# Masked scores that stay in PSUM, row maxima subtracted by TensorE, bias products behind the key projection, and first gate weights split by GpSimd alone

## The chip, the cores and the metric

The kernel runs on the 8 cores of one Trainium2 chip, four on each die. Every core computes 256 of the 2,048 tokens from start to end and talks to no other. The metric is the device time of one execution in microseconds, which the slowest core sets. Five engines work side by side on a core: TensorE (PE, with its weight loads as PEld), VectorE (DVE), ScalarE (ACT), GpSimd (POOL) and SyncE (SP), which issues nearly all transfers. Each takes its own instructions in program order and waits on semaphores that the others raise.

## The reference, cut to what matters

Four residual blocks follow each other, each behind a layer norm: cross attention, a mixture of 32 experts with a shared one, a second cross attention, and a mixture of 8 experts of which 4 can be picked. The change touches the first attention and the gate weights of the first mixture.

```python
q, k, v = x @ wq.T + wq_b, ctx @ wq.T + wq_b, ctx @ wq.T + wq_b   # one matrix for the three
scores = einsum('bqd,bkd->bqk', qh, kh) / sqrt(8)                 # 16 heads of 8, 32 keys
scores = where(mask, 0.0, scores)                                 # masked scores are 0, not -inf
attn = softmax(scores, axis=-1)
x = x + einsum('bqk,bkd->bqd', attn, vh) @ out_w.T + out_b
...
g = xf @ gate_up[:64].T; u = xf @ gate_up[64:].T                   # per expert, then silu(g) * u
```

## The kernel before

A core's 256 tokens are two tiles of 128 rows. The first attention packs its small heads so that a 128 by 128 product holds four groups of 32 tokens against four blocks of 32 keys. Its scores come in four units of 128 x 256 float32 (`UNITS`, two a tile), each in a PSUM bank of its own (`score_bank`, L344).

**Start.** TensorE runs filler products on zeros (`warm`, L395, 512 columns each unless a narrower bank is given), then the key projection (L407), three fillers, the first half of the spread keys (L414), four products that put the query bias into two banks (L422: a float32 product is issued as two instructions, so two products make four), the two transposes of the normalised rows (L428), the second half of the spread keys, and the query products (L438), which add to the biases. VectorE copies the transposes out (L957) and builds the blocked queries (L968). ScalarE builds the blocked keys (L768).

**Scores to probabilities.** TensorE writes a unit's scores with two products (L450). VectorE multiplies by a mask of zeros and ones into the SBUF tile `probs` (L978) and takes the maximum of each 32 keys (L983). GpSimd subtracts that maximum in place (L1288). ScalarE takes the exponential in place (L781). VectorE transposes 32 by 32 blocks (L997), all four units only behind the last maximum. TensorE then multiplies with the blocked values in 64 small products (L468), 32 a tile, each group of 16 waiting for its unit's transposes. Ahead of them in TensorE's order stand the first products of the attention's residual sum (L458 adds the input rows through an identity, L459 the output bias), which need only that the mask has left the two score banks that they reuse, and two fillers.

**Behind it.** VectorE divides by the denominators (L1009, L1011), TensorE transposes and projects (L475, L483), and a layer norm (L912 to L926, with the inverse deviation on GpSimd, L1263) leads to the first mixture, whose gate products begin at L527.

**Weight splits.** Each float32 weight w is used as two float16 parts, a high one (ScalarE, L752) and what is left (`split_low`, L311). On VectorE the low part is one instruction (L317), on GpSimd it is two, a scaling (L329) and a subtraction (L336). `LO_ENGINE` (L250) says which engine splits which chunk; the first layer's gate weights have four chunks, of which VectorE takes the third, between the attention's division and the layer norm (L1014). The order on every engine is written out by hand, and every wait is a semaphore count.

Of the kernel before, what the change touches and what calls it, by code (L numbers as in the profile page):

```python
# [15 lines left out]
P = 128  # L16
# [76 lines left out]
def build_program():  # L93
# [15 lines left out]
    with ExitStack() as stack:  # L109
        def sb(name, shape, dt=F32):  # L110
            return stack.enter_context(nc.sbuf_tensor(name, shape, dt))
# [58 lines left out]
        probs, probs_t = sb("probs", [P, TILES, 512]), sb("probs_t", [P, TILES, 512])  # L170
        row_max = sb("row_max", [P, TILES, 16])
        den_inv, o_rows, o_t = sb("den_inv", [P, TILES, 16]), sb("o_rows", [P, TILES, P]), sb("o_t", [P, TILES, P])
# [76 lines left out]

        LO_ENGINE = [["PPDP", "PPPP", ""], ["DDDPP", "DDDPP", "PPDDD"]]  # L250
        wlo_dve, wlo_pool = ([[sem(f"wlo_{e}{y}_{k}") if e in LO_ENGINE[y][k] else None for k in range(3)] for y in (0, 1)] for e in "DP")
# [142 lines left out]
        def _(pe):  # L394
# [11 lines left out]
            pe.wait_ge(ld_keys, 16)  # L406
            pe.matmul(m_ps[:, 0, 0:CTX0], wq_t, ctx0_t, start=True, stop=True).then_inc(kp_mm, 1)  # L407
            warm(3)

# [7 lines left out]
            spread_keys(0)  # L417
            pe.wait_ge(kp_done, 1)
            pe.wait_ge(ld_rows, 16)
            pe.wait_ge(pool_consts, 3)  # L420
            for t in range(TILES):
                pe.matmul(q_bank[t], rows_sb[:, 2 * P:3 * P], ones_row[:, 0:P], start=True, stop=False)  # L422

# [10 lines left out]
            turn_rows("q0", q_turn_bank)  # L434
            spread_keys(1)
            for t in range(TILES):
                pe.wait_ge(xnt_done["q0"], t + 1)
                pe.matmul(q_bank[t], wq_t, xn_t[:, t, :], start=False, stop=True).then_inc(query_mm, 1)  # L438
            warm(4, acc_ps[:, 0:TOK])


            for u in range(UNITS):
                t = u // 2
                pe.wait_ge(kblock_done, 4 * t + 4)
                pe.wait_ge(query_dve, t + 1)
                if u == 1:
                    pe.wait_ge(vkeys_done, 1)
                for i in (2 * (u % 2), 2 * (u % 2) + 1):
                    h = 4 * t + i
                    mm = pe.matmul(score_bank[u][:, i % 2 * P:(i % 2 + 1) * P], q_t[:, h, :, :].rearrange("p g l -> p (g l)"),  # L450
                                   kblock[:, h, :, :].rearrange("p c j -> p (c j)"), start=True, stop=True)
                mm.then_inc(score_mm, 1)


            pe.wait_ge(ld_first, 16)
            for t in range(TILES):
                pe.wait_ge(mask_done, t + 1)
                pe.matmul(xa_bank[t], ident, x_in[:, t, :], start=True, stop=False)  # L458
                pe.matmul(xa_bank[t], ones_row[:, 0:P], rows_sb[:, 0:P], start=False, stop=False)  # L459
            warm(2)  # L460
# [286 lines left out]
        def _(act):  # L747
# [14 lines left out]
            act.wait_ge(kp_mm, 1)  # L762
            act.activation(kp_t[:, :], m_ps[:, 0, 0:CTX0], ACT.Identity, bias=wq_b).then_inc(kp_done, 1)
            def key_blocks(half, parts):
# [13 lines left out]
            def exponentials(u):  # L778
                act.wait_ge(shift_done, u + 1)
                tile = probs[:, u // 2, unit_cols(u)]  # L780
                act.activation(tile, tile, ACT.Exp, scale=SCALE0).then_inc(exp_done, 1)  # L781

# [127 lines left out]
        def _(dve):  # L910
# [65 lines left out]
            def masked_scores(u):  # L976
                dve.wait_ge(score_mm, u + 1)
                dve.tensor_tensor(probs[:, u // 2, unit_cols(u)].rearrange("p (q n) -> p q n", q=2), score_bank[u].rearrange("p (q n) -> p q n", q=2),  # L978
                                  keep[:, :].unsqueeze(1).broadcast_to((P, 2, P)), ALU.mult).then_inc(mask_done, 1)

            def row_maxima(u):
                dve.wait_ge(mask_done, u + 1)
                dve.tensor_reduce(row_max[:, u // 2, 8 * (u % 2):8 * (u % 2) + 8], by_key(probs[:, u // 2, unit_cols(u)]), AX_X,  # L983
                                  ALU.max).then_inc(max_done, 1)

# [19 lines left out]
            for t in range(TILES):  # L1005
# [7 lines left out]
                                  inv.unsqueeze(3).broadcast_to((P, 4, 4, HD0)), ALU.mult).then_inc(o_done, 1)  # L1013
            split_low(dve, 0, 0, 2, wlo_dve)  # L1014

# [243 lines left out]
        def _(pool):  # L1259
# [24 lines left out]

            for u in range(UNITS):
                pool.wait_ge(max_done, u + 1)
                tile = probs[:, u // 2, unit_cols(u)].rearrange("p (r j) -> p r j", j=KEYS)
                pool.tensor_tensor(tile, tile, row_max[:, u // 2, 8 * (u % 2):8 * (u % 2) + 8].unsqueeze(2).broadcast_to((P, 8, KEYS)),  # L1288
                                   ALU.subtract).then_inc(shift_done, 1)

            pool.wait_ge(pool_consts, 4)
# [4 lines left out]
            split_low(pool, 0, 0, 0, wlo_pool)  # L1296
            scale_weights(pool, 0, 0, 1)
            inverse_sigma("f0")
            less_high(pool, 0, 0, 1, wlo_pool)

# [92 lines left out]
```

## Time and profile before

| | us |
|---|---|
| median of three runs | 89.92 |
| lowest and highest | 89.25, 90.38 |
| the profiled execution | 90.03 |
| its span on the slowest core | 88.5 |
| spans of all cores | 87.2 to 88.5 |
| busy: TensorE products, weight loads | 78.8, 58.7 |
| busy: VectorE, ScalarE, GpSimd | 59.3, 51.2, 54.1 |

The span runs from the first to the last instruction of a core; the execution's own time is 1.5 us longer. A busy TensorE is not a TensorE at its peak, as ends of products are modelled. Times in rows count from the span's start. A row's brackets hold the engine's idle time before it and what ended that.

### The profile page before, as it was taken

The page shows a single profiled execution, that of the slowest core. Times are in us where ns is not written, and L with a number is a line of the kernel's source. Part 1 is how long each engine was busy: PE and PEld are TensorE (multiplying, and loading weights), DVE is VectorE, ACT ScalarE, POOL GpSimd, SP SyncE. Part 2 cuts the span into 40 slices and gives each one's busy share as a digit, 9 for nine tenths or more (in the row PEclk, how much of TensorE's full clock was granted, in tenths as well). Part 3 has the DMA queues.
Part 4 walks back from the last instruction along what each step waited for, and adds up shares of the span by engine and source line. Part 5 has one row for each costly group of instructions (what it writes and reads, how often), then busy time and mean ns, then how long its engine had stood idle before and what let it go on. Part 6 is the DMA issues. An engine that isn't in the chain of part 4 may idle for free.

```text
span 88.4 us, 2332 instructions; the slowest of 8 cores (87.2 to 88.5 us)
## 1 busy us (share of the span) xinstructions
PE 78.8 (89%) x619; PEld 58.7 (66%) x619; DVE 59.3 (67%) x175; ACT 51.2 (58%) x110; POOL 54.1 (61%) x63
## 2 busy tenths in 40 slices
PE   2999894978998999999998999979998999999960
PEld 1447772732786878888786668735866877768940
DVE  2284969784577599889726298654679969975410
ACT  2317923477699899200077447895969395854400
POOL 6031357897999996895003035089999296899900
PEclk9999999999999999999999999999999999999999
DMA  0979998999997200890690000000000000000001
GB/s 9 259 193 242 299 315 279 334 316 324 331 349 296 93 0 0 265 386 13 189 438 26 0 0 0 0 0 7 0 0 4 0 11 0 0 0 0 7 0 59
DMA packets 3102, 11.14 MB, mean 126 GB/s; under 512 B 489, under 2 KB 1042, under 8 KB 2578
## 3 DMA queue, kind: packets, MB, share of 16 engines
q1 hardware_dynamic: 2946, 10.84, 37.3%
q10 hardware_dynamic: 144, 0.15, 0.6%
q8 instruction: 6, 0.10, 0.4%
q14 instruction: 6, 0.05, 0.2%
HBM read 10.86 MB, written 0.13 MB: 124 GB/s over the span
## 4 chain that ended last, share of the span: by engine, by line
PE 67%; DVE 13%; issue 9%; ACT 4%; POOL 2%; DVEq 1%; ACTq 0%; POOLq 0%
PE acc_ps L582 10%; PE up_ps L555 6%; PE acc_ps L398 5%; PE up_ps L557 5%; PE up_ps L556 5%; PE acc_ps L590 3%; PE acc_ps L592 2%; PE acc_ps L591 2%; PE up_ps L468 2%; PE m_ps L428 2%; PE m_ps L569 2%; DVE probs L978 2%; POOL rstd_f L1263 2%; PE up_ps L671 2%; PE gate_ps L527 2%
## 5 line engine op out<-in xcount | busy, mean ns | idle before, releaser
L329 POOL TENSOR_TENSOR w_raw<-w_raw,weight_scale 128x512 f32<-128x512 f32 (+1 forms) x13 | 15.2, 1173 | 0.8 <-ACT w1hi L752 0.8
L1307 POOL TENSOR_TENSOR hid_lo<-wkv_sb,hid_hi 128x512 f16<-128x512 f32 x10 | 12.1, 1237 | 3.0 <-ACT hid_hi L816 3.0
L1142 DVE SCALAR_TENSOR_TENSOR wkv_sb<-up_ps,silu 128x512 f32<-128x512 f32 (+1 forms) x12 | 7.8, 662 | 3.0 <-PE up_ps L557 3.0
L816 ACT ACTIVATE hid_hi<-wkv_sb 128x512 f16<-128x512 f32 x10 | 6.3, 628 | 5.5 <-DVE wkv_sb L1142 5.5
L582 PE MATMUL acc_ps<-wkv_sb,w_raw 128*128 128x256 f32 x38 | 9.5, 384 | 0.0
L336 POOL TENSOR_TENSOR w0lo<-w_raw,w0hi 128x512 f16<-128x512 f32 (+1 forms) x7 | 8.6, 1226 | 0.9
L398 PE MATMUL acc_ps<-zeros 128*128 128x512 f16 (+1 forms) x29 | 9.1, 442 | 0.0
L752 ACT ACTIVATE w1hi<-w_raw 128x512 f16<-128x512 f32 (+1 forms) x15 | 8.7, 646 | 0.0
L336 POOL TENSOR_TENSOR w1lo<-w_raw,w1hi 128x640 f16<-128x640 f32 (+1 forms) x6 | 8.2, 1364 | 0.9
L582 PEld LDWEIGHTS acc_ps<-wkv_sb,w_raw 128*128 128x128 f32 x38 | 6.7, 190 | 1.1 <-issue 0.3
L317 DVE SCALAR_TENSOR_TENSOR w1lo<-w_raw,w1hi 128x512 f16<-128x512 f32 x9 | 7.2, 819 | 0.0
L808 ACT ACTIVATE silu<-gate_ps 128x512 f32<-128x512 f32 (+1 forms) x11 | 6.2, 575 | 0.6 <-PE gate_ps L531 0.6
L555 PE MATMUL up_ps<-xchi,w1hi 128*128 128x256 f16 (+1 forms) x24 | 6.1, 277 | 0.5 <-DVE xclo L1237 0.3
L756 ACT ACT_TABLE_LOAD x4 | 5.1, 1283 | 1.6 <-POOL weight_scale L1270 1.5
L557 PE MATMUL up_ps<-xchi,w1lo 128*128 128x256 f16 (+1 forms) x24 | 6.0, 272 | 0.0
L556 PE MATMUL up_ps<-xclo,w1hi 128*128 128x256 f16 (+1 forms) x24 | 6.0, 272 | 0.0
L852 ACT ACTIVATE y_t<-acc_ps 128x128 f32<-128x128 f32 x2 | 0.4, 274 | 8.9 <-PE acc_ps L582 8.9
L591 PE MATMUL acc_ps<-hid_lo,w1hi 128*128 128x256 f16 x20 | 5.5, 272 | 0.0
L592 PE MATMUL acc_ps<-hid_hi,w1lo 128*128 128x256 f16 x20 | 5.5, 272 | 0.0
L590 PE MATMUL acc_ps<-hid_hi,w1hi 128*128 128x256 f16 x20 | 5.4, 272 | 0.0
L752 ACT ACTIVATE w0hi<-w_raw 128x512 f16<-128x512 f32 (+1 forms) x8 | 5.0, 657 | 0.1
L398 PEld LDWEIGHTS acc_ps<-zeros 128*128 128x128 f16 x29 | 3.3, 120 | 2.5 <-issue 1.4
(283 smaller groups left out, 217.8 us busy)
## 6 DMA issues: line engine op xcount, KB each, us to landing
w_raw<-w_gate SPq DMA_DIRECT2D x1, 1408.0 KB, 16.9
w_raw<-w_up SPq DMA_DIRECT2D x1, 1408.0 KB, 5.8
w_raw<-w_down SPq DMA_DIRECT2D x1, 1408.0 KB, 5.7
wkv_sb<-wkv SPq DMA_DIRECT2D x1, 1024.0 KB, 9.7
w_raw<-w_gate SPq DMA_DIRECT2D x3, 256.0 KB, 6.1
w_raw<-w_up SPq DMA_DIRECT2D x1, 576.0 KB, 11.3
w_raw<-w_down SPq DMA_DIRECT2D x1, 576.0 KB, 13.5
w_raw<-w_up SPq DMA_DIRECT2D x2, 256.0 KB, 11.8
```

Source lines behind the costliest of these rows:

```text
L329: engine.tensor_tensor(raw[:, cols], raw[:, cols], weight_scale[:, :].broadcast_to((P, cols.stop - cols.start)), ALU.mult).then_inc(scaled, 1)
L336: engine.tensor_tensor(lo[:, which, cols], raw[which][:, cols], hi[:, which, cols], ALU.subtract).then_inc(done[layer][which], 1)
L398: pe.matmul(bank, zeros[:, 0:P], zeros[:, 0:bank.shape[-1]], start=True, stop=True)
L555: pe.matmul(bank, hi[:, 1, cols], x_hi, start=True, stop=False)
L556: pe.matmul(bank, hi[:, 1, cols], x_lo, start=False, stop=False)
L557: mm = pe.matmul(bank, lo[:, 1, cols], x_hi, start=False, stop=True)
L582: mm = pe.matmul(acc_ps[:, 0:TOK], WEIGHTS[layer][0][2][:, s * P:(s + 1) * P], hid[:, n % RING, i * TOK:(i + 1) * TOK], start=(s == 0), st ...
L590: pe.matmul(acc_ps[:, 0:TOK], hi[:, 2, cols], hid_hi[:, r, tok], start=(s == 0), stop=False)
L591: pe.matmul(acc_ps[:, 0:TOK], hi[:, 2, cols], hid_lo[:, r, tok], start=False, stop=False)
L752: act.activation(hi[:, which, cols], raw[which][:, cols], ACT.Copy, scale=SW).then_inc(whi_done[layer][which], 1)
L1142: done = dve.scalar_tensor_tensor(hid[:, r, 0:w], factor, COMB * (SW if n in FLOAT_STEPS else 1.0), silu[:, step_of(n)[1], 0:w], op0=ALU.m ...
L1307: pool.tensor_tensor(hid_lo[:, n % RING, :], hid[:, n % RING, :], hid_hi[:, n % RING, :], ALU.subtract).then_inc(lo_done, 1)
```

## The change

Four edits, all in the first attention and around it. The mask is applied in place in PSUM and the maximum, negated, is read from there. TensorE adds the negated maxima to the bank with an identity product over 256 broadcast columns, in place of GpSimd's subtraction, and ScalarE takes the exponential from PSUM into `probs`. Since two of the score banks are thereby in use up to the exponential, the first products of the residual sum wait for it and move between and behind the subtractions. The second score product of a bank no longer starts the bank anew. The bias products of the query move directly behind the key projection, which gets another bank, and the fillers change in number. GpSimd splits all four chunks of the first gate weights, so that VectorE's one goes.

```diff
-        LO_ENGINE = [["PPDP", "PPPP", ""], ["DDDPP", "DDDPP", "PPDDD"]]
+        LO_ENGINE = [["PPPP", "PPPP", ""], ["DDDPP", "DDDPP", "PPDDD"]]
...
             pe.wait_ge(ld_keys, 16)
-            pe.matmul(m_ps[:, 0, 0:CTX0], wq_t, ctx0_t, start=True, stop=True).then_inc(kp_mm, 1)
-            warm(3)
+            pe.matmul(m_ps[:, 1, 0:CTX0], wq_t, ctx0_t, start=True, stop=True).then_inc(kp_mm, 1)
+            pe.wait_ge(ld_rows, 16)
+            pe.wait_ge(pool_consts, 3)
+            for t in range(TILES):
+                pe.matmul(q_bank[t], rows_sb[:, 2 * P:3 * P], ones_row[:, 0:P], start=True, stop=False)
+            warm(2)
             pe.wait_ge(spread_done, 1)
...
             spread_keys(0)
-            pe.wait_ge(kp_done, 1)
-            pe.wait_ge(ld_rows, 16)
-            pe.wait_ge(pool_consts, 3)
-            for t in range(TILES):
-                pe.matmul(q_bank[t], rows_sb[:, 2 * P:3 * P], ones_row[:, 0:P], start=True, stop=False)
...
             spread_keys(1)
+            pe.wait_ge(kp_done, 1)
             for t in range(TILES):
                 pe.wait_ge(xnt_done["q0"], t + 1)
                 pe.matmul(q_bank[t], wq_t, xn_t[:, t, :], start=False, stop=True).then_inc(query_mm, 1)
-            warm(4, acc_ps[:, 0:TOK])
+            warm(2)
...
-                                   kblock[:, h, :, :].rearrange("p c j -> p (c j)"), start=True, stop=True)
+                                   kblock[:, h, :, :].rearrange("p c j -> p (c j)"), start=(i % 2 == 0), stop=True, skip_group_check=True)
                 mm.then_inc(score_mm, 1)
-            pe.wait_ge(ld_first, 16)
-            for t in range(TILES):
-                pe.wait_ge(mask_done, t + 1)
+            def less_max(u):
+
+                pe.wait_ge(max_done, u + 1)
+                pe.matmul(score_bank[u], ident, less_row_max[:, u // 2, 8 * (u % 2):8 * (u % 2) + 8].unsqueeze(2).broadcast_to((P, 8, KEYS)),
+                          start=False, stop=True, skip_group_check=True).then_inc(shift_done, 1)
+
+            def rows_ahead(t):
+                pe.wait_ge(exp_done, t + 1)
                 pe.matmul(xa_bank[t], ident, x_in[:, t, :], start=True, stop=False)
                 pe.matmul(xa_bank[t], ones_row[:, 0:P], rows_sb[:, 0:P], start=False, stop=False)
+
+            pe.wait_ge(ld_first, 16)
+            for u in range(3):
+                warm(1)
+                less_max(u)
+            rows_ahead(0)
+            less_max(3)
+            rows_ahead(1)
             warm(2)
...
             def exponentials(u):
                 act.wait_ge(shift_done, u + 1)
-                tile = probs[:, u // 2, unit_cols(u)]
-                act.activation(tile, tile, ACT.Exp, scale=SCALE0).then_inc(exp_done, 1)
+                act.activation(probs[:, u // 2, unit_cols(u)], score_bank[u], ACT.Exp, scale=SCALE0).then_inc(exp_done, 1)
...
             def masked_scores(u):
                 dve.wait_ge(score_mm, u + 1)
-                dve.tensor_tensor(probs[:, u // 2, unit_cols(u)].rearrange("p (q n) -> p q n", q=2), score_bank[u].rearrange("p (q n) -> p q n", q=2),
+                tile = score_bank[u].rearrange("p (q n) -> p q n", q=2)
+                dve.tensor_tensor(tile, tile,
                                   keep[:, :].unsqueeze(1).broadcast_to((P, 2, P)), ALU.mult).then_inc(mask_done, 1)
...
-                dve.tensor_reduce(row_max[:, u // 2, 8 * (u % 2):8 * (u % 2) + 8], by_key(probs[:, u // 2, unit_cols(u)]), AX_X,
-                                  ALU.max).then_inc(max_done, 1)
+                dve.tensor_reduce(less_row_max[:, u // 2, 8 * (u % 2):8 * (u % 2) + 8], by_key(score_bank[u]), AX_X, ALU.max,
+                                  negate=True).then_inc(max_done, 1)
...
-            split_low(dve, 0, 0, 2, wlo_dve)
...
-            for u in range(UNITS):
-                pool.wait_ge(max_done, u + 1)
-                tile = probs[:, u // 2, unit_cols(u)].rearrange("p (r j) -> p r j", j=KEYS)
-                pool.tensor_tensor(tile, tile, row_max[:, u // 2, 8 * (u % 2):8 * (u % 2) + 8].unsqueeze(2).broadcast_to((P, 8, KEYS)),
-                                   ALU.subtract).then_inc(shift_done, 1)
-
...
             split_low(pool, 0, 0, 0, wlo_pool)
-            scale_weights(pool, 0, 0, 1)
+            split_low(pool, 0, 0, 1, wlo_pool)
+            scale_weights(pool, 0, 0, 2)
             inverse_sigma("f0")
-            less_high(pool, 0, 0, 1, wlo_pool)
+            less_high(pool, 0, 0, 2, wlo_pool)
```

## Rows read from the trace of the kernel before

**Rows 1.** Spans of the cores and their mean granted clock, three of eight.
```profile
core 0: 88.5 us, clock 0.961
core 1: 88.5 us, clock 1.000
...
core 5: 87.2 us, clock 1.000
```

**Rows 2.** Chain that ended last, core 0, in time: start, length, what, count.
```profile
14.69 2.40 PE up_ps L468 x64
...
41.62 4.01 PE acc_ps L582 x18
```

**Rows 3.** Timeline of TensorE, core 5: start, length, line, operation.
```profile
14.68 2.04 PE L468 MATMUL up_ps<-vblock,probs_t 128*32 128x36 f32 x64 [1.19 <-DVE probs_t L997]
```

**Rows 4.** Timeline of TensorE, core 1: early fillers and value products.
```profile
4.83 1.44 PE L398 MATMUL acc_ps<-zeros 128*128 128x512 f16 x3
...
16.03 2.05 PE L468 MATMUL up_ps<-vblock,probs_t 128*32 128x36 f32 x64 [1.20 <-DVE probs_t L997]
```

**Rows 5.** Busy us by stretch, core 0: PE, PEld, DVE, ACT, POOL, PEclk, DMA, GB/s.
```profile
13.00:15.00 2.00, 0.80 (x15) 0.35 (x15) 1.90 (x6) 0.83 (x2) 1.52 (x4) 1.00 0.91 252
15.00:17.00 2.00, 2.00 (x60) 1.92 (x54) 1.34 (x5) 1.04 (x2) 1.71 (x4) 0.55 0.98 276
...
19.00:21.00 2.00, 2.00 (x11) 0.62 (x10) 1.13 (x5) 1.97 (x4) 0.51 (x2) 0.50 0.97 350
```

**Rows 6.** The same view of core 5, one stretch.
```profile
13.00:15.00 2.00, 0.81 (x16) 0.35 (x16) 1.90 (x6) 0.83 (x2) 1.52 (x4) 1.00 0.89 298
```

**Rows 7.** Timeline of VectorE, core 0: first copy, maxima, one mask, next layer norm.
```profile
7.62 0.29 DVE L957 COPY xn_t<-m_ps 128x128 f32<-128x128 f32 x1
...
10.78 0.42 DVE L983 TENSOR_REDUCE row_max<-probs 128x8 f32<-128x256 f32 x1
11.11 0.41 DVE L978 TENSOR_TENSOR probs<-gate_ps,keep 128x256 f32<-128x256 f32 x1
12.06 0.42 DVE L983 TENSOR_REDUCE row_max<-probs 128x8 f32<-128x256 f32 x1 [0.53 <-DVE probs L978]
...
12.91 0.42 DVE L983 TENSOR_REDUCE row_max<-probs 128x8 f32<-128x256 f32 x1
...
13.77 0.42 DVE L983 TENSOR_REDUCE row_max<-probs 128x8 f32<-128x256 f32 x1
...
19.11 0.30 DVE L912 BATCH_NORM_STATS2 bn_f<-gate_ps 128x6 f32<-128x128 f32 x1 [0.68 <-PE gate_ps L483]
```

**Rows 8.** Timeline of GpSimd, core 0: two subtractions and the first weight scaling.
```profile
11.34 0.62 POOL L1288 TENSOR_TENSOR probs<-probs,row_max 128x256 f32<-128x256 f32 x1 [0.22 <-DVE row_max L983]
12.62 0.62 POOL L1288 TENSOR_TENSOR probs<-probs,row_max 128x256 f32<-128x256 f32 x1 [0.66 <-DVE row_max L983]
...
15.54 1.04 POOL L329 TENSOR_TENSOR w_raw<-w_raw,weight_scale 128x512 f32<-128x512 f32 x1
```

**Rows 9.** Timeline of TensorE, core 0: biases, first transpose, residual groups, fillers.
```profile
6.54 0.48 PE L422 MATMUL m_ps<-ones_row,rows_sb 1*128 1x128 f32 x2
...
7.18 0.33 PE L428 MATMUL m_ps<-late_sb,xn_q 128*128 128x128 f32 x1
...
11.32 0.39 PE L458 MATMUL gate_ps<-first_sb,late_sb 128*128 128x128 f32 x2
...
12.05 0.49 PE L458 MATMUL gate_ps<-first_sb,late_sb 128*128 128x128 f32 x2
...
12.88 0.60 PE L398 MATMUL acc_ps<-zeros 128*128 128x512 f16 x2
```

**Rows 10.** VectorE groups by shape, core 0: busy us, mean ns, idle before.
```profile
L1066 DVE TENSOR_REDUCE group_best<-m_ps 128x16 f32<-128x64 f32 x1 | 0.2, 225 | 0.1
...
L1093 DVE TENSOR_REDUCE weight_sum<-picked 128x2 f32<-128x66 f32 x1 | 0.2, 222 | 0.1
```

More of the change, by code:

```diff
@@ L170, in build_program @@
         probs, probs_t = sb("probs", [P, TILES, 512]), sb("probs_t", [P, TILES, 512])
-        row_max = sb("row_max", [P, TILES, 16])
+        less_row_max = sb("less_row_max", [P, TILES, 16])
         den_inv, o_rows, o_t = sb("den_inv", [P, TILES, 16]), sb("o_rows", [P, TILES, P]), sb("o_t", [P, TILES, P])
@@ L762, in _ @@
             act.wait_ge(kp_mm, 1)
-            act.activation(kp_t[:, :], m_ps[:, 0, 0:CTX0], ACT.Identity, bias=wq_b).then_inc(kp_done, 1)
+            act.activation(kp_t[:, :], m_ps[:, 1, 0:CTX0], ACT.Identity, bias=wq_b).then_inc(kp_done, 1)
             def key_blocks(half, parts):
```

## The prediction

> **What bounds the kernel now.** I read the cores first: the metric is the slowest one, and cores 0 and 1 tie at 88.5 us while core 5 needs 87.2 [rows 1]. Then the chain of waits: from 14.69 us it runs through TensorE's 64 value products [rows 2], and what precedes them is VectorE alternating masks and maxima with almost no gap [rows 7]. So the stage that the change rewrites, from about 10 to 17 us, lies on the path, first on VectorE and then on TensorE.
>
> Is a delay there passed on to the end? Cores 5 and 1 answer it. Their value products start at 14.68 and at 16.03 us [rows 3, 4] and take the same 2.04 and 2.05 us; their spans are 87.2 and 88.5 us [rows 1]. 1.35 us late in attention is 1.3 us late at the end: I price each microsecond before or in the value products at one microsecond of time.
>
> The cores differ through TensorE's clock. Core 1 began at the low level (1.2 GHz), its three early filler products taking 1.44 us [rows 4]. Core 0 had the high level (2.4 GHz) between 13 and 15 us and then fell: granted 0.55 between 15 and 17 us, 0.50 between 19 and 21 [rows 5], after TensorE had worked only 0.80 of the 2 us before. Its 64 products took 2.40 us [rows 2]. Core 5 worked 0.81 of the same 2 us and kept 1.00 [rows 6]. So core 0's loss is chance in part; it comes to about 88.5 - 87.2 = 1.3 us, as both cores reach the value products at 14.69 and 14.68.
>
> The profiled execution took 90.03 us for its span of 88.5, 0.11 above the median of three runs, 89.92. I sum against 90.03 and take 0.1 off at the end.
>
> **The first scores.** The four bias products move ahead of the key products. They held up the transposes: they start at 6.54, the first transpose at 7.18 us [rows 9], and VectorE copies its result at 7.62 [rows 7]. One filler of three goes as well, at the low clock a third of 1.44 = 0.48 us [rows 4]. Against that stands a new wait: TensorE now waits for the loaded row of biases ahead of two fillers, the key products and the transposes. No row shows when that row lands, only that it was there by 6.54 us. If it came that late, two fillers (0.45) would follow the biases and the transposes would stand 0.6 us or so later than now. Bounds: -0.5 and +0.6. I take 0, near the middle, since nothing tells which.
>
> **Masks and maxima.** They stay on VectorE, eight instructions, now with PSUM on both sides. The nearest rows are two small reductions, 225 ns from PSUM and 222 ns from SBUF [rows 10], and the mask, which reads PSUM already, costs 0.41 against the SBUF maximum's 0.42 [rows 7]. I take 0; with eight times up to 0.02 the end is +0.15.
>
> The second maximum starts 0.53 us late: its mask ends at 11.52, it starts at 12.06 [rows 7]. GpSimd's first subtraction runs from 11.34 to 11.96 [rows 8], so it could be in the way, and then this time comes back. But the third maximum starts at 12.91, on time, in the middle of the second subtraction (12.62 to 13.24) [rows 7, 8]. So I keep the 0.53 in the sum; its other end is -0.47, as some 0.06 of it remain between any mask and maximum.
>
> The Trainium skill (SBUF — State Buffer, Who interferes with whom) says that a VectorE reduction on this chip does not contend with GpSimd for SBUF. By that rule the stall stays and the gain is 0; by contention it would be 0.47 us. The third maximum agrees with the rule.
>
> **The subtraction moves from GpSimd to TensorE.** On GpSimd it was 0.62 us, 0.14 behind the maximum (11.20 to 11.34) [rows 7, 8]. On TensorE it is one float32 product of 256 columns, which is issued as two; eighteen instructions of that shape (L582) took 4.01 us, 0.223 each [rows 2], so 0.45 us and a drain. That alone is a tie. What isn't a tie is the queue: TensorE takes its work in program order, and the change puts things between the last maximum and the value products.
>
> Before, the two groups of four products that start the residual (L458, L459) ran at 11.32 and 12.05 with the fillers following at 12.88 [rows 9]: 0.73 and 0.83 us, at a time when TensorE waited anyway. Now the first group stands behind the third subtraction, the last subtraction behind that group, and the second group and two fillers (0.45) behind the last subtraction. From the end of the third maximum: 0.14 to the start, 0.45 subtraction, 0.73 residual, 0.45 last subtraction, 0.73 residual, 0.45 fillers = 2.95 us. The last maximum ends 0.86 after the third (12.91 to 13.77) [rows 7], so the value products start 2.09 us behind it. Before: 14.19 to 14.69 = 0.50. **+1.59 us.** If TensorE caught up with the last maximum, only 0.14 + 0.45 + 0.73 + 0.45 = 1.77 would lie behind it: +1.27. With both residual groups at 0.83 it is +1.79. The 64 products take their 2.04 us wherever they start, and the last transposed probabilities, which come through the last subtraction, are there before the last quarter of them is reached, so nothing is won back.
>
> **GpSimd's splits.** Freed of four subtractions, GpSimd starts its weight splits behind the gate tables at about 11.7 instead of 15.54 [rows 8], and takes over the third chunk from VectorE. VectorE did that chunk in the gap in which it then waited 0.68 us for TensorE at 19.11 [rows 7], so its removal gives 0. GpSimd's added pair of instructions (1.04 us and about as much again) falls into the time it has won. It reaches the next shared point, the inverse deviation after attention, without being late: cost 0, and if that cover went, the pair's 2.1 us would stand in front of it.
>
> **Sum:** 90.03 + 0 + 0 + 1.59 + 0 = 91.6, less the 0.1 to the median: **91.5 us.** With the unknowns at their ends, 91.5 - 0.5 - 0.47 - 0.32 = 90.2 and 91.5 + 0.6 + 0.15 + 0.2 = 92.45.
>
> **Rivals.** A, the stall goes with GpSimd's subtractions: -0.47, 91.0 us. For it: the second maximum starts 0.10 behind the end of the subtraction. Against it: the third.
>
> B, on the other side, the clock holds. The place is TensorE between 13 and 15 us, which idled before [rows 5]; the new subtractions, residual groups and fillers fill it, so a core like 0 keeps 2.4 GHz through the value products and gets 1.3 us back. That decides the result only if no core like 1, late for another reason, is left to set the time, and if the order on TensorE costs less than the 1.3. With the low end of the path (+1.27), the stall gone (-0.47) and the clock back (-1.3) it gives 91.5 - 1.59 + 1.27 - 0.47 - 1.3 = 89.4 us, faster than before. Core 1 at 88.5 speaks against it.
> The Trainium skill (TensorE: Matmul & The Clock Gate, Why this matters for your kernels) says to keep TensorE supplied, since idle stretches between bursts send it back to its low level. By that rule core 0 keeps its clock here; core 5, which idled as long and kept it, only half agrees.
>
> C, the clock is lost early. The change takes one full-width filler out of the start and puts four products with a single row each in front of the others. A core like 5 that stays low into the scores becomes like core 1 (+1.35, from 87.2 to 88.5, which alone moves no maximum over the cores). A core like 1 that stays low into the value products pays up to core 0's 1.3; I take 0.9, as only part of that stretch would be hit: 91.5 + 0.9 = 92.4 us, slower by over 2%.
>
> D, the early order brings its full 0.5 on the slow cores: 91.0, no other sign than A.
>
> **Chances.** The forecast 0.45, A and D together 0.27, B 0.12, C 0.16. What this measurement can tell from no change is about 2%: below 88.1 is faster, above 91.7 slower. Slower: most of C (0.13) and a third of the forecast (0.14), 0.27. Faster by over 2%: 0.03, as even B stops at 89.4. Within: 0.70. The range runs from 89.8, which leaves out half of B, to 92.4, which leaves out the upper part of C.
>
> **What would show it.** The value products (L468) start about 2.1 us behind the end of the last maximum instead of 0.50, and the releaser of TensorE there is its own queue, not the transposed probabilities. The last subtraction waits for the residual group, not for the maximum. The second maximum is late by 0.53 still, or the stall has gone. The first transpose stands before 7.18 us or behind it. GpSimd's first split starts near 12 us with nothing waiting for it. The prediction is wrong if the value products start as soon as the transposed probabilities allow, or if cores end within 0.5 us of now with that start 1.6 us later.

## The result, and the profile after

The changed kernel takes **92.44 us** (median of four runs, 92.11 to 92.91) against 90.15 for the kernel before in the same comparison: a ratio of 1.029, 95% interval 1.019 to 1.039. It is slower. The forecast was 91.5 with a range up to 92.4; the time lies 0.04 us above that range and almost a microsecond above the forecast.

The profiled execution took 92.11 us, the lowest of the four, for a span of 90.5. The cores first, as in [rows 1]:

```profile
core 0: 88.5 us, clock 1.000
core 1: 89.6 us, clock 1.000
...
core 5: 89.9 us, clock 1.000
...
core 7: 90.5 us, clock 1.000
```

Core 0, one of the two slowest before, is now the quickest, and all others lie over 89.5. To see where the time went I cut every core's span at five marks that both traces have: the first transpose, the end of the last maximum, the first and the last value product, and the first gate product of the mixture. Worked out from the starts in the two traces, for the slowest cores (core 1 before, core 7 after) and as the median of the eight:

| stretch (us) | before, core 1 | after, core 7 | before, median | after, median |
|---|---|---|---|---|
| start to first transpose | 7.89 | 8.19 | 7.18 | 7.32 |
| to the end of the last maximum | 7.64 | 7.43 | 7.00 | 7.58 |
| to the first value product | 0.50 | 2.31 | 0.50 | 2.31 |
| to the last value product | 1.85 | 1.39 | 1.85 | 1.39 |
| to the first gate product | 6.09 | 6.10 | 6.09 | 6.10 |
| to the end | 64.52 | 65.06 | 64.58 | 65.09 |

Between the slowest cores that is +0.08 in the first two lines together, +1.81, -0.46, +0.01 and +0.54: 1.98 us, the difference of the spans (88.5 and 90.5). Three lines carry it.

**The queue of TensorE.** Its timeline on core 0, which answers [rows 9] and the value products of [rows 2] (start, length, line, operation):

```profile
12.88 0.67 PE L457 MATMUL m_ps<-less_row_max,late_sb 128*128 128x256 f32 x2
13.39 0.38 PE L462 MATMUL gate_ps<-first_sb,late_sb 128*128 128x128 f32 x2
13.70 0.48 PE L463 MATMUL gate_ps<-rows_sb,ones_row 1*128 1x128 f32 x2
14.11 0.70 PE L457 MATMUL m_ps<-less_row_max,late_sb 128*128 128x256 f32 x2
14.65 0.38 PE L462 MATMUL gate_ps<-first_sb,late_sb 128*128 128x128 f32 x2
14.96 0.48 PE L463 MATMUL gate_ps<-rows_sb,ones_row 1*128 1x128 f32 x2
15.38 0.61 PE L398 MATMUL acc_ps<-zeros 128*128 128x512 f16 x2
15.91 1.59 PE L480 MATMUL up_ps<-vblock,probs_t 128*32 128x36 f32 x64
```

No row has a bracket: from 12.88 us TensorE never waits. Read the starts as a ladder: subtraction 0.51, residual group 0.72, subtraction 0.54, residual group 0.73, fillers 0.53. The 64 value products, which were paced by VectorE's transposes and took 2.05 [rows 4], now find all of them done and take 1.59.

**VectorE's maxima.** The second one is late as in [rows 7], with no subtraction left on GpSimd. VectorE on core 0, the second mask, the second maximum and the last one:

```profile
10.51 0.42 DVE L990 TENSOR_TENSOR gate_ps<-gate_ps,keep 128x256 f32<-128x256 f32 x1
11.44 0.42 DVE L995 TENSOR_REDUCE less_row_max<-gate_ps 128x8 f32<-128x256 f32 x1 [0.51 <-DVE gate_ps L990]
...
13.18 0.42 DVE L995 TENSOR_REDUCE less_row_max<-m_ps 128x8 f32<-128x256 f32 x1
```

**The tail.** The half microsecond behind the first gate products sits at one place, the second mixture's first products with the weighted tokens, which wait for the low parts of these (`xclo`). With TensorE's products of core 5 before and core 7 after laid side by side in order, from the first gate product on, they keep step to 0.1 us up to there and stand 0.51 apart from there on. VectorE and GpSimd at that place, core 7 of the changed kernel and then core 5 of the kernel before:

```profile
69.29 1.00 DVE L1248 SCALAR_TENSOR_TENSOR xclo<-weighted,xchi 128x256 f16<-128x256 f32 x1 [0.63 <-ACT xchi L901]
68.97 1.03 POOL L329 TENSOR_TENSOR w_raw<-w_raw,weight_scale 128x512 f32<-128x512 f32 x1
```
```profile
66.15 0.43 DVE L1237 SCALAR_TENSOR_TENSOR xclo<-weighted,xchi 128x256 f16<-128x256 f32 x1 [0.15 <-ACT xchi L890]
66.18 1.29 POOL L329 TENSOR_TENSOR w_raw<-w_raw,weight_scale 128x512 f32<-128x512 f32 x1
```

Before, VectorE starts 0.03 us ahead of GpSimd's scaling and takes 0.43; after, it starts behind it and takes 1.00. The bracket puts its idle 0.63 down to ScalarE, but ScalarE's instruction had ended 0.45 earlier (it starts at 68.42 and takes 0.417, so 68.84). Nothing that the trace shows held VectorE for the rest.

In many runs of the experiments below, and of the kernel before beside them, some cores ran the middle of the kernel at a lower granted clock, so whole times and ratios are given only where enough runs were free of it, and elsewhere stretches of the table that lie before that part or come from undisturbed cores (mean granted clock over 0.95), and the median span of all undisturbed cores in all runs of a kernel. By that last measure the kernel before has 87.8 us, or 87.6 in the last comparison, and the changed kernel 89.7.

### The profile page after: what moved, and what is told of

It is laid out like the page before. It is cut to its first block, busy times and chain, and to the rows that moved or that the text cites. A ratio compares the mean times of both kernels' runs of the same rounds, so it can differ in the third digit from the quotient of the medians.

```text
span 90.5 us, 2345 instructions; the slowest of 8 cores (88.5 to 90.5 us)
## 1 busy us (share of the span) xinstructions
PE 81.5 (90%) x627; PEld 60.9 (67%) x627; DVE 58.1 (64%) x174; ACT 50.9 (56%) x110; POOL 53.3 (59%) x61
## 4 chain that ended last, share of the span: by engine, by line
PE 67%; DVE 11%; issue 8%; DMA 4%; ACT 3%; POOL 2%; SPq 1%; DVEq 1%; POOLq 0%; ACTq 0%
PE acc_ps L594 9%; PE up_ps L567 6%; PE up_ps L569 5%; PE up_ps L568 5%; DMA rows_sb<-rows 4%; PE acc_ps L602 2%; PE acc_ps L604 2%; PE acc_ps L603 2%; PE acc_ps L398 2%; PE m_ps L581 2%; PE m_ps L427 2%; POOL rstd_f L1274 2%; PE up_ps L683 2%; PE gate_ps L539 2%; PE m_ps L457 1%
## 5 line engine op out<-in xcount | busy, mean ns | idle before, releaser
L329 POOL TENSOR_TENSOR w_raw<-w_raw,weight_scale 128x512 f32<-128x512 f32 (+1 forms) x14 | 15.8, 1130 | 0.8 <-ACT w1hi L764 0.8
L336 POOL TENSOR_TENSOR w0lo<-w_raw,w0hi 128x512 f16<-128x512 f32 (+1 forms) x8 | 9.7, 1216 | 1.0
L398 PE MATMUL acc_ps<-zeros 128*128 128x512 f16 x29 | 9.8, 448 | 0.0
L1274 POOL TENSOR_TENSOR rstd_f<-var_eps_f,minus_half 128x2 f32<-128x2 f32 x2 | 1.4, 690 | 7.8 <-DVE var_eps_f L933 7.8
```

What stands on the lines that cost most here:

```text
L329: engine.tensor_tensor(raw[:, cols], raw[:, cols], weight_scale[:, :].broadcast_to((P, cols.stop - cols.start)), ALU.mult).then_inc(scaled, 1)
L336: engine.tensor_tensor(lo[:, which, cols], raw[which][:, cols], hi[:, which, cols], ALU.subtract).then_inc(done[layer][which], 1)
L398: pe.matmul(bank, zeros[:, 0:P], zeros[:, 0:bank.shape[-1]], start=True, stop=True)
```

## Theories

**N, the number.** I counted VectorE's instructions in the trace, waits included. After 6 us only two in the changed kernel start over 0.25 us after both their own wait is met and the instruction ahead has ended: the 60th, which is the second maximum (0.45), and the 316th, which is that `xclo` (0.40), 256 apart. The kernel before has the 60th at the same maximum (0.47). Its 316th is the second `weighted`, two instructions ahead of the first `xclo`, as it has two instructions more ahead of it (the wait and the split of the third weight chunk): it too is issued about 0.4 us after its wait, but the first `weighted` is running meanwhile, so only 0.03 us of it shows. By N, the removed split moved a late start from a covered place to an open one.

The Trainium skill (Runtime: NRT & Kernel Launch, Instruction fetch mechanics) says that an engine's instructions are fetched in blocks of 256, and that the cost of crossing into the next one is mostly hidden. The distance of 256 agrees. A late start, by these traces, is one of 0.40 to 0.47 us, and it was hidden at one of the four places counted. What VectorE waits for there, no row names: the experiments test the count, and that the fetch is the reason is not shown.

**Rivals of N:** the maximum is late for what it is; the tail is GpSimd's price for the third chunk.

**F, the front,** and **Q, the queue,** for the other lines of the table, stand with their experiments.

## Experiments on VectorE's late starts

**One more memset, kernel before.**

```diff
             dve.memset(comb_pair[:, :, 2 * E0:], 0.0).then_inc(dve_consts, 1)
+            dve.memset(spare[:, 0:1], 0.0)
```

> The kernel before with one more tiny memset early on VectorE (its result is not used). Theory N (number): VectorE starts its 60th and its 316th instruction of the trace, waits counted, some 0.4 us late, whatever they are, 256 apart; in the kernel before the 60th is the second maximum. With one more instruction the 60th is the wait ahead of that maximum and is fetched while the mask still runs: the second maximum starts within 0.1 us of its mask's end, the way from the first transpose to the last maximum's end is 0.45 shorter on a core at the high clock (7.01 before, so 6.55), and the time falls by 0.45 us (ratio 0.995). From the first gate product to the end stays at 64.5 to 64.6. Rival W (work): the stall comes from what the instructions are or from GpSimd's subtraction beside it; then the second maximum is 0.53 late still and the ratio is 1.000.

VectorE on core 3, the second mask and the second maximum, and GpSimd's first subtraction:

```profile
11.00 0.41 DVE L980 TENSOR_TENSOR probs<-gate_ps,keep 128x256 f32<-128x256 f32 x1
11.51 0.42 DVE L985 TENSOR_REDUCE row_max<-probs 128x8 f32<-128x256 f32 x1
11.22 0.61 POOL L1290 TENSOR_TENSOR probs<-probs,row_max 128x256 f32<-128x256 f32 x1 [0.22 <-DVE row_max L985]
```

The gap is 0.10 on all eight cores, and from the first transpose to the last maximum's end it is 6.58 instead of 7.00. The median span falls from 87.8 to 87.2. N holds; GpSimd's subtraction now runs beside the maximum (11.22 to 11.83), so it was not in the way. One part of the expectation missed: the tail stays at 64.5 on two of the four undisturbed cores and is 65.1 on the other two, where GpSimd's scaling starts 0.07 us ahead of `xclo`, as on two cores of the kernel before (last section).

**The same memset, changed kernel** (`after_plus_one`).

> The changed kernel with the same one memset early on VectorE. Theory N: both late starts are hidden, the 60th instruction being a wait under a running mask and the 316th a wait under a running product with the weights of the second mixture. The last maximum ends 0.45 earlier behind the first transpose, and from the first gate product to the end it is 64.6 us as in the kernel before instead of 65.08: 0.9 us less than the changed kernel in all, 91.5 us, ratio to the kernel before about 1.018. Rival W: as the changed kernel, 92.4 us, ratio 1.029, the tail at 65.08.

The second maximum is late by 0.12, the tail is 64.51 on the median of six cores instead of 65.09, and the median span falls from 89.7 to 89.1, by 0.6 of the 0.9 us expected. Both late starts went with one idle instruction.

**Two memsets in the place of the removed split, changed kernel.**

```diff
                                   inv.unsqueeze(3).broadcast_to((P, 4, 4, HD0)), ALU.mult).then_inc(o_done, 1)
+            dve.memset(spare[:, 0:1], 0.0)
+            dve.memset(spare[:, 1:2], 0.0)
```

> The changed kernel with two tiny memsets on VectorE where the split of the third chunk stood (they stand for the wait and the instruction that went). Theory N: the second maximum is 0.5 late still, but the 316th instruction is again the second weighting, hidden behind the first, so from the first gate product to the end it is 64.6 instead of 65.08: 0.5 us less than the changed kernel, 91.9 us. Rival G (GpSimd doing the third chunk costs the half microsecond): 65.08 still, 92.4 us.

The second maximum is 0.51 late still, the tail 64.50. VectorE and GpSimd at `xclo`, core 1:

```profile
68.15 0.42 DVE L1251 SCALAR_TENSOR_TENSOR xclo<-weighted,xchi 128x256 f16<-128x256 f32 x1
68.18 1.29 POOL L330 TENSOR_TENSOR w_raw<-w_raw,weight_scale 128x512 f32<-128x512 f32 x1
```

VectorE is ahead again, and 0.42 long. GpSimd still does all four chunks here, so it is the count on VectorE, not GpSimd's added work, that sets the tail. The median span is 89.2.

**The weight splits alone, kernel before** (the lists of `LO_ENGINE`, VectorE's split and GpSimd's order, as in the change).

> The kernel before with the edit of the weight splits alone (GpSimd does all four chunks of the first gate weights, GpSimd still subtracts the maxima). Theory N: VectorE has two instructions fewer ahead of the second mixture, so its 316th falls on the first product of the low token parts, which starts 0.4 late: from the first gate product to the end 65.1 instead of 64.5 to 64.6, nothing else moves: +0.5 us, ratio 1.006. The prediction's own step says 0: 64.5 to 64.6, ratio 1.000. Rival G: the tail's half microsecond comes from GpSimd's extra pair of instructions (2.1 us), which with the subtractions still on GpSimd has no cover: then it is longer here than in the changed kernel, up to 2 us, and it is late before the first gate products or in the first mixture, not in the second.

The tail of theory N came, 65.13 (median of six undisturbed cores; 65.1 was expected), and so did the late gate products of rival G, which the expectation by N had left out: the stretch to the first gate product is 7.20 instead of 6.09, and N has no part in that. GpSimd and VectorE on core 3:

```profile
20.32 1.04 POOL L329 TENSOR_TENSOR w_raw<-w_raw,weight_scale 128x512 f32<-128x512 f32 x1
21.32 0.69 POOL L1262 TENSOR_TENSOR rstd_f<-var_eps_f,minus_half 128x2 f32<-128x2 f32 x1
```
```profile
22.12 0.73 DVE L926 TENSOR_SCALAR xn_f<-gate_ps,mv_f,rstd_f 128x128 f32<-128x128 f32 x2 [1.73 <-POOL rstd_f L1262]
```

With the subtractions still on GpSimd, its third scaling stands in front of the inverse deviation, and VectorE waits 1.73 us for that. In the changed kernel the scaling ends at 17.48 and GpSimd idles 3.32 us before the same instruction (core 0): there the cover is real. The edit of the splits needs that of the subtractions.

## Experiments on the front and on the queue

**The old start in the changed kernel** (biases, fillers, bank of the key projection).

> The changed kernel with the start as before: bias products between the spread keys and the transposes, the key projection in its old bank, three fillers behind it and four narrow ones behind the query products. Theory F (front): the early bias products cost the slow cores time, three of the eight cores waited up to 0.82 us for the loaded row of biases, and five had the low clock through the scores; undone, no core waits for that row, the first transpose stands between 7.06 and 7.9 us on all cores instead of 6.4 to 8.2, and from it to the last maximum's end it is 7.0 to 7.2 us on most cores instead of 7.4 to 8.3; the value products of the slowest undisturbed core start about 1 us earlier than the changed kernel's 17.9. Rival (the prediction's step, 0): the value products of the median core start as late as in the changed kernel, 17.3 us.

The first transposes stand between 7.01 and 7.37 and the way to the last maximum is 7.06 on seven cores. The last maximum of the median core ends at 14.19 instead of 15.05, the median span is 89.3 instead of 89.7. F holds: the value products of the slowest core start at 16.74 instead of 17.93, as expected, and of the median core at 16.5 instead of 17.4. Over all runs the median span gives back only 0.4 of these 0.9 us.

**The row loaded earlier** (ahead of the late constants on SyncE's queue).

> The changed kernel with the row of biases loaded ahead of the late constants on SyncE's queue. If the wait for the row makes the front late, no core waits for it any more, all bias products start within 0.4 us of the key projection (4.8 to 5.0), and the first transpose comes at 7.3 us at the latest (a core at the low clock) instead of 8.2. If the late clock alone does it, the first transposes stay spread up to 7.3 or 8 us with no wait for the row. If the transfer merely changes places with the constants, the transposes wait for those instead and nothing is won.

In the changed kernel three cores (2, 4 and 7) waited for the row, 0.29, 0.54 and 0.82 us; this is core 4:

```profile
5.53 0.76 PE L411 MATMUL m_ps<-ones_row,rows_sb 1*128 1x128 f32 x2 [0.54 <-DMA rows_sb<-rows]
```

With the earlier load all biases start by 5.05, the latest first transpose is 7.40 instead of 8.19, and the latest of the last maxima ends at 14.98 instead of 15.61. But most cores stay slow: 7.46 from the first transpose to the last maximum, and a median span of 89.7 as without the edit. The wait makes the latest cores, and something else the rest.

**Fillers first.**

```diff
-            pe.wait_ge(ld_rows, 16)
...
-                pe.matmul(q_bank[t], rows_sb[:, 2 * P:3 * P], ones_row[:, 0:P], start=True, stop=False)
-            warm(2)
+            warm(3)
+            pe.wait_ge(ld_rows, 16)
...
+                pe.matmul(q_bank[t], rows_sb[:, 2 * P:3 * P], ones_row[:, 0:P], start=True, stop=False)
```

> The changed kernel with three fillers directly behind the key projection and the bias products behind them (it had the biases first and two fillers behind them). If the late clock of the changed kernel's front comes from what TensorE does between 4.9 and 6 us (few columns in the bias products, a wait for the row), full fillers there bring the clock up before 7 us on most cores, and from the first transpose to the last maximum's end it is 7.0 to 7.1 as with the old front. If it comes from the bias products standing in one piece ahead of the transposes at all, most cores stay low until after 9 us and it is 7.4 to 7.9.

Six of eight cores have the high level (2.4 GHz) before the query products. That can be read off one row: the first two query products, here on core 7, and then on core 5 of the changed kernel, which is at the low level (1.2 GHz):

```profile
7.86 0.46 PE L438 MATMUL m_ps<-xn_t,keys_sb 128*128 128x128 f32 x2 [0.21 <-DVE xn_t L968]
```
```profile
8.29 0.76 PE L438 MATMUL m_ps<-xn_t,keys_sb 128*128 128x128 f32 x2
```

The way from the first transpose to the last maximum is 7.00 on those six, the median span 89.2, the ratio to the kernel before 1.014 (1.005 to 1.024). So the biases may stand ahead of the transposes, if full-width fillers stand ahead of them. The edit also has one filler more, three for two, and no run tells the order from the number. Why two cores still came late (7.46 and 7.96) is open; one of them, core 6, came late in two other kernels of the same comparison too (7.54 and 7.61).

**Residual groups behind the value products** (`rows_ahead(t)` behind the value products of tile t, `warm(2)` left out).

> The changed kernel with TensorE's queue put in another order: the four subtractions directly behind each other's maxima, the two residual groups behind the value products of their tile, and the two fillers ahead of the value products left out. Theory Q (queue): the value products start 0.5 us behind the last maximum's end, as in the kernel before, instead of 2.31, and take about 2 us instead of 1.59 as they wait for transposes again, so that the first gate products come 1.2 to 1.4 us earlier behind that maximum. If the subtraction or the exponential out of PSUM is itself the slow part, the start stays above 1.2 us.

TensorE on core 0:

```profile
13.87 0.67 PE L457 MATMUL m_ps<-less_row_max,late_sb 128*128 128x256 f32 x2 [0.20 <-DVE less_row_max L993]
14.47 0.92 PE L477 MATMUL up_ps<-vblock,probs_t 128*32 128x36 f32 x32
15.32 0.49 PE L462 MATMUL gate_ps<-first_sb,late_sb 128*128 128x128 f32 x2
...
16.15 0.92 PE L477 MATMUL up_ps<-vblock,probs_t 128*32 128x36 f32 x32
17.00 0.49 PE L462 MATMUL gate_ps<-first_sb,late_sb 128*128 128x128 f32 x2
```

The value products do start early, 0.75 behind the last maximum. Nothing of it arrives: their stretch grows from 1.39 to 2.40, with one residual group in its middle, and the next from 6.10 to 6.51. From the last maximum to the first gate product it is 9.66 instead of 9.80. The 1.2 to 1.4 us that I expected were wrong: the groups cost their time in the new place as well, and that although two fillers (0.53 in the changed kernel) went too. The span agrees (median 89.8).

**Residual groups between the subtractions.**

```diff
-            for u in range(3):
+            for u in range(2):
                 warm(1)
                 less_max(u)
-            rows_ahead(0)
-            less_max(3)
-            rows_ahead(1)
-            warm(2)
+            for u in range(2):
+                rows_ahead(u)
+                less_max(u + 2)
```

> The changed kernel with the first residual group between the second and the third subtraction, the second group between the third and the fourth, and without three fillers (one ahead of the third subtraction, two ahead of the value products). Theory Q (what stands between the last maximum and the value products is the cost of the queue): behind the fourth subtraction nothing is left, so the value products start about 1.0 us behind the last maximum instead of 2.31; both residual groups lie where TensorE waits for maxima, so from the value products' end to the first gate product it stays 6.10. From the last maximum's end to the first gate product about 9.0 instead of 9.80. If the residual groups cost their 1.5 us wherever they stand, as behind the value products, it is 9.6 or more.

TensorE on core 7:

```profile
12.57 0.38 PE L462 MATMUL gate_ps<-first_sb,late_sb 128*128 128x128 f32 x2
...
13.30 0.70 PE L457 MATMUL m_ps<-less_row_max,late_sb 128*128 128x256 f32 x2
13.83 0.38 PE L462 MATMUL gate_ps<-first_sb,late_sb 128*128 128x128 f32 x2
...
14.56 0.70 PE L457 MATMUL m_ps<-less_row_max,late_sb 128*128 128x256 f32 x2
15.19 1.82 PE L479 MATMUL up_ps<-vblock,probs_t 128*32 128x36 f32 x64
```

1.54 to the value products and 9.27 to the first gate product: 0.53 of the 0.8 expected. From 12.57 on the two groups and the third subtraction run in one piece, and that takes longer than VectorE needs for its last maximum: this ends at 13.65, and the fourth subtraction starts at 14.56, 0.91 behind it. So the groups are not free here either. Nor does the run show them to be cheaper: the edit also leaves out the two fillers behind the last subtraction, which took 0.53 in the changed kernel, all that was won. The ratio is 1.023 (1.017 to 1.029), the median span 89.2.

**What is left of the change.** Two kernels combine the mended steps: old start, one memset, and the residual groups behind the value products (`all_mended`) or between the subtractions, there also with the second context's normalisation moved behind VectorE's last two transposes (`best_of_change`).

> The changed kernel with the start as before, TensorE's queue as in the run with the residual groups behind the value products, and one more tiny memset early on VectorE; what is left of the change is the masked scores in PSUM, the subtraction on TensorE and GpSimd's splits. If the three steps are the whole loss, its cores do as the kernel before with that memset does: 6.58 us from the first transpose to the last maximum's end, 0.5 to the value products, 64.5 from the first gate product to the end, spans 86.6 to 88 us on undisturbed cores, about 0.5 us under the kernel before. If something else of the change costs time, they stay above 88.

> The changed kernel with the start as before, the residual groups between the subtractions and no fillers behind them, one more tiny memset early on VectorE, and VectorE's normalisation of the second context behind its last two transposes. It keeps the masked scores in PSUM, the subtraction on TensorE and GpSimd's splits. 6.63 from the first transpose to the last maximum, some 9.0 from there to the first gate product against 8.44 in the kernel before, 64.5 from there: some 0.1 us over the kernel before, spans of undisturbed cores near 87.9. If the change brings a gain once its new waits are gone, it is below the kernel before with one memset (87.2).

`all_mended`: 6.64 to the last maximum, 9.66 from there to the first gate product, tail 64.52, median span 88.4. `best_of_change`: 6.64, 9.45 (some 9.0 was expected), 64.53, and a median span of 88.0; ratio 1.016 (1.009 to 1.023). In the profiled execution one core of the eight sets the time:

```profile
core 3: 87.7 us, clock 0.999
...
core 6: 90.5 us, clock 1.000
```

Everything but the queue is back where the kernel before with a memset has it; from the last maximum to the first gate product both still need a microsecond more than its 8.44. What is left in that stretch is the subtraction on TensorE, and the residual groups, which must wait for the score banks that it keeps in use up to the exponential, and so no longer fit into TensorE's idle time. No run gives the groups other banks or moves the subtraction alone back to GpSimd, so how the microsecond divides between the two is open.

**The kernel before with one memset, again,** as the version that beats both.

> The kernel before with one more tiny memset early on VectorE, a second time, beside the three others: the second maximum within 0.1 us of its mask's end, 6.58 from the first transpose to the last maximum, undisturbed cores 0.5 us under the kernel before. The lowest time of the four.

```profile
core 3: 86.7 us, clock 1.000
...
core 6: 88.7 us, clock 1.000
```

89.57 us against 90.41 for the kernel before beside it: a ratio of **0.988** (0.984 to 0.993); the median span is 86.8 against 87.6. One tiny memset is worth 1.2%, more than the 0.45 us expected. The way from the first transpose to the last maximum accounts for 0.42 of it on most cores. A likely part of the rest is the clock: in this comparison 32 of the 132 undisturbed cores of the kernel before have a mean granted clock of 0.961 or 0.962, as core 0 in [rows 1], and a median span of 88.2, against 87.4 for those at 0.99 and over; with the memset none of 96 has. In the trace of this run all eight cores are granted 1.00 from 13 to 19 us, where core 0 of the kernel before fell to 0.55 and 0.50. That the shorter wait on VectorE is the reason is not shown.

## Why the prediction was wrong

**The step that failed is the one on VectorE's share of the splits.** "Its removal gives 0" was argued from the work: the chunk lay in a gap, so taking it out moves nothing there. That is right where it was. But the removal cost 0.5 us in the tail (65.09 against 64.58), with no bound for it in the range; two memsets in its place took it back. With +0.54 the sum of 91.6 is 92.2 against the profiled 92.11, and the forecast of 91.5 is 92.0, inside the range and 0.4 from the time.

**The queue term held in kind, and missed in two sizes that nearly cancel.** Forecast +1.59, measured 2.31 - 0.50 = +1.81. The chain was as written; the residual groups took the 0.73 assumed, but each subtraction and the two fillers took 0.51 to 0.54, not 0.45, the price from eighteen products of another kind in a row. And "nothing is won back" was wrong: the value products, starting late, no longer wait for transposes, 1.39 from first to last instead of 1.85. Net +1.35 where 1.59 stood.

**The front, 0.** The slowest core moved by +0.08, inside the bounds, but that is in part luck: core 1 before was late on its own account (7.64 to the last maximum against 7.00). The median core moved by +0.67 in the end of its last maximum (14.38 to 15.05), which a maximum over eight cores hides. Its mechanism was that of rival C, the early clock lost: seven of the eight cores took over 7.4 us from first transpose to last maximum, against two before. Its price was wrong, as no core stayed low into the value products, which take 1.59 on all eight. The row's landing, which I had as the reason for the upper bound, did hold three cores, by up to 0.82 us. Rival D's gain came on cores 0 and 6 alone (first transpose at 6.36 and 6.60 against 7.18 and 7.16), not on the slow ones.

**Masks and maxima, 0.** 7.06 against 7.00 with the old start: +0.06, inside the bound of 0.15.

**The stall stays.** It did, and rival A fell, on a ground that was half of the matter: GpSimd was rightly excluded, but the reason was in VectorE's own count, visible in the trace of the kernel before.

**GpSimd, 0.** Right with the subtractions gone (3.32 us of slack). The price without that cover was put at 2.1 us; measured alone it was 1.11.

**Rival B, the clock holds.** Its mechanism came in full on the cores like 0, its effect did not decide. The stretches of [rows 5] on core 0:

```profile
13.00:15.00 2.00, 2.00 (x11) 1.53 (x11) 1.90 (x5) 0.64 (x3) 1.97 (x2) 1.00 0.96 292
15.00:17.00 2.00, 2.00 (x56) 1.46 (x56) 1.00 (x4) 0.92 (x2) 1.86 (x3) 1.00 1.02 312
```

TensorE is busy throughout and keeps 1.00 where it fell to 0.55; core 0 ends at 88.5 though its value products start 1.22 later. It is no longer the core that counts. In the four runs of the changed kernel none of the 32 cores has a mean granted clock under 0.97, where a quarter of those of the kernel before have (last comparison). By the rule that the prediction took from the Trainium skill (TensorE: Matmul & The Clock Gate, Why this matters for your kernels) a supplied TensorE keeps its clock; the trace agrees here, with 1.00 in both stretches.

Of the measured median, 92.44, the profile explains its own 92.11. The other 0.33 lies in the slowest cores of the other three runs (90.6 to 91.3 us against 90.5), of which there is no trace.

## What to carry to other kernels

Price a removed instruction not only by its own time but by what it shifts: here two instructions of VectorE, 256 apart, came late wherever they stood, and one or two idle instructions put them under running work again. When a product is moved to the engine that the next stage waits for, count everything queued behind it up to that stage, and also the pacing that a later start takes away. Where eight cores differ by their clock, compare stretches core by core before believing a maximum.

## What the hardware showed that I had not expected

- VectorE started its 60th and 316th instruction of the trace 0.40 to 0.47 us late on all eight cores of every trace here in which nothing covered them. ScalarE and GpSimd start nothing over 0.25 us late after 6 us in the kernels before and after; TensorE is left open.
- A start 0.03 or 0.06 us earlier or later decides half a microsecond. In the kernel before, core 5's `xclo` starts at 66.15 against GpSimd's scaling at 66.18 and takes 0.43; on core 2 it is the other way round:

```profile
66.68 1.25 DVE L1237 SCALAR_TENSOR_TENSOR xclo<-weighted,xchi 128x256 f16<-128x256 f32 x1 [0.15 <-ACT xchi L890]
66.62 1.04 POOL L329 TENSOR_TENSOR w_raw<-w_raw,weight_scale 128x512 f32<-128x512 f32 x1
```

  It ends behind GpSimd's instruction, and TensorE's products, counted from each core's first gate product, are 0.12 us behind those of core 5 up to there and 0.54 afterwards. The one that starts second is stretched: GpSimd's scaling from 1.04 to 1.29 on core 5. The Trainium skill (SBUF — State Buffer, Who interferes with whom) says that a VectorE instruction with two inputs in SBUF contends with a GpSimd instruction that reads SBUF, and that the order of issue decides who waits. The trace agrees in both orders. So the 316th instruction's 0.4 us make VectorE lose that race: its first `xclo` takes 0.43 on six cores of the kernel before and 1.25 on two, and 1.00 on all eight of the changed kernel.
- A like case: the second context's normalisation of 32 rows takes 0.29 us before. On core 0 of the changed kernel it starts 0.05 us behind GpSimd's scaling, which now runs earlier, takes 1.06 and ends just behind it:

```profile
14.20 1.06 DVE L937 TENSOR_SCALAR xn_ctx<-ctx_sb,mv_ctx,rstd_ctx 32x128 f32<-32x128 f32 x1
14.15 1.03 POOL L329 TENSOR_TENSOR w_raw<-w_raw,weight_scale 128x512 f32<-128x512 f32 x1
```

  It cost nothing here, as the value products came later still.
